# Unread products on TensorE, and another order of weight splitting, in a vision tower with routed experts

### What does this kernel compute?

```python
# 576 tokens: 64 images of 9 patches; D 192, 12 heads of 8, 8 experts, 2 for each token, hidden 768
h = layernorm(layernorm(patches) @ W_proj + b_proj)            # patches: 576 x 4096
q = cos(layernorm(h)[..., :96]) * cos(theta)                   # queries, keys and values are one
h = h + (softmax(q @ q.T / sqrt(8)) @ q) @ W_combine.T         # 9 tokens of an image, per head
xf = layernorm(h)
logits = xf @ router_w.T
top_logits, top_idx = top_k(logits, 2); top_w = softmax(top_logits)
for e in range(8):
    w_e = sum(top_w * (top_idx == e), axis=-1)
    out = out + (silu(xf @ Wg[e].T) * (xf @ Wu[e].T)) @ Wd[e].T * w_e[:, None]
h = h + out
```

### What does the change do?

TensorE gets `keep_busy`: bf16 products of 128x512 whose result nobody reads, 75 of them between the parts of attention, routing and just before the first rows are turned for the chunks. They wait for nothing of their own, and write to banks whose contents are not in use at that place. Twelve more pieces (32 to 35 and 44 to 51) go to VectorE: four between the parts of attention, eight in the steps of the first four chunks. ScalarE's rounding runs up to six pieces earlier. GpSimd does pieces up to 43 before the routing's index computation, and of the rest only 52 to 59, with the first `add_out` no longer behind eight pieces. The clearing of `qp` moves behind GpSimd's other constants.

```diff
-    VEC_PIECES = (60, 61, 62, 63)
+    VEC_PIECES = (32, 33, 34, 35, 44, 45, 46, 47, 48, 49, 50, 51, 60, 61, 62, 63)
...
-            load_pieces(2 * STAGES, 46)
+            load_pieces(2 * STAGES, 50)
...
-            g.memset(qp[:, :, :, :], 1.0)
...
+            g.memset(qp[:, :, :, :], 1.0)
...
-            rests(0, 10)
+            rests(0, 13)
             square_adds(3)
...
-            rests(10, 36)
+            rests(13, 40)
             low_parts(0)
-            rests(36, 38)
+            rests(40, 41)
             low_parts(1)
-            rests(38, 40)
+            rests(41, 44)
...
-            rests(40, 48)
             add_out(0)
-            rests(48, 50)
+            rests(52, 54)
             scatter_rows(0, 2)
             add_out(1)
-            rests(50, 52)
+            rests(54, 56)
             scatter_rows(2, 4)
             add_out(2)
-            rests(52, 54)
+            rests(56, 58)
             scatter_rows(4, 7)
+            rests(58, 60)
             add_out(3)
-            rests(54, 56)
             scatter_rows(7, 10)
-            rests(56, 60)
...
-            high_parts(24, 25)
+            high_parts(27, 29)
             weighed_out(0)
...
-            high_parts(31, 37)
+            high_parts(36, 42)
             rows(1)
             keep_h1(1)
             both_choices(1)
-            high_parts(37, 40)
+            high_parts(42, 45)
...
-            high_parts(40, 42)
+            high_parts(45, 48)
...
-                more = min(2 if r == 0 and c else 1, NP * E - high)
-                high_parts(high, high + more)
-                high += more
+                if n >= 2 and high < NP * E:
+                    high_parts(high, high + 1)
+                    high += 1
...
             weighed(2)
+            rests(32, 34)
             normed(0)
             weighed(3)
+            rests(34, 35)
             weighed(4)
+            rests(35, 36)
             normed(1)
...
+                if r != 1 and c < 4:
+                    rests(44 + 2 * c + r // 2, 45 + 2 * c + r // 2)
...
+            def keep_busy(bank, n):
+
+                for _ in range(n):
+                    mm(pcol(bank, 0, BANK), before[:, :], spread(ones_b[:, :].rearrange("p (o c) -> p o c", o=1), 1, BANK // P),
+                       start=True, stop=True)
...
             turn_queries(2)
+            keep_busy(3, 5)
             scores(0)
+            keep_busy(7, 8)
             scores(1)
             weigh(0)
+            keep_busy(7, 3)
             turn_back(0)
             scores(2)
             weigh(1)
+            keep_busy(7, 3)
             turn_back(1)
             weigh(2)
+            keep_busy(3, 3)
             turn_back(2)
+            keep_busy(3, 6)
...
             route(0)
+            keep_busy(6, 10)
             turn_normed(1)
+            keep_busy(6, 4)
             route(1)
+            keep_busy(6, 10)
...
+            keep_busy(4, 5)
             turn_rows(0)
+            keep_busy(4, 2)
```

More of the change, by code:

```diff
@@ L453, in _ @@
                              h1[0:rows, a:a + n, :]).then_inc(out_base, 16)
-            load_pieces(46, NP * E)
+            load_pieces(50, NP * E)
             sp.wait_ge(scattered, 16 * 2 * TILES)
@@ L748, in _ @@
             load_x(2)
-            squares(1, 0, NG)
-            high_parts(0, 5)
+            for j in range(NG):
+                squares(1, j, j + 1)
+                if j >= 3:
+                    high_parts(j - 3, j - 2)
+            high_parts(5, 7)
             sc.wait_ge(tok_done, 2)
@@ L755, in _ @@
                 squares(2, j, j + 1)
-                if 2 <= j < 7:
-                    high_parts(3 + j, 4 + j)
+                if j in (3, 5, 7):
+                    high_parts(7 + j // 2 - 1, 7 + j // 2)
             theta_angle = [ps[0:TOK, 4 * BANK + i * Q:4 * BANK + (i + 1) * Q] for i in range(2)]
             cosine(0, ctheta[0:TOK, :], theta_angle[1], theta_angle[0])
-            high_parts(10, 12)
+            high_parts(10, 13)
             squares(3, 0, 3)
@@ L764, in _ @@
                 squares(3, j, j + 1)
-                if j < 6:
-                    high_parts(9 + j, 10 + j)
-            high_parts(15, 16)
+                high_parts(10 + j, 11 + j)
             squares(4, 0, 3)
-            high_parts(16, 17)
+            high_parts(18, 20)
             cosine_of(0)
             squares(4, 3, NG)
-            high_parts(17, 24)
+            high_parts(20, 26)
             turned(0)
@@ L775, in _ @@
             turned(2)
+            high_parts(26, 27)
             attend(0)
-            high_parts(24, 25)
+            high_parts(27, 29)
             weighed_out(0)
             attend(1)
-            high_parts(25, 26)
+            high_parts(29, 31)
             weighed_out(1)
             attend(2)
-            high_parts(26, 27)
+            cosine_of(1)
             weighed_out(2)
-            high_parts(27, 28)
-            cosine_of(1)
             turned(3)
@@ L792, in _ @@
             attend(3)
-            high_parts(28, 29)
+            high_parts(31, 33)
             weighed_out(3)
             attend(4)
-            high_parts(29, 30)
+            high_parts(33, 35)
             weighed_out(4)
-            high_parts(30, 31)
+            high_parts(35, 36)
             outputs(3)
@@ L844, in _ @@
             rows_high(0)
-            high = 42
+            high = 48
             for n in range(NSTEP):
@@ L1326, in _ @@
             turn_outputs(2)
+            keep_busy(3, 3)
             scores(3)
             project(0)
+            keep_busy(7, 6)
             scores(4)
             weigh(3)
+            keep_busy(7, 3)
             turn_back(3)
             weigh(4)
+            keep_busy(3, 3)
             turn_back(4)
+            keep_busy(3, 3)
             turn_outputs(3)
             turn_outputs(4)
+            keep_busy(3, 2)
             project(1)
```

### Where does the old version spend its time?

The page is one execution under the profiler, slowest core; times in us unless marked ns, Lnnn a source line. Parts: engine busy times, 40 slices in busy tenths (PEclk is TensorE's granted clock), DMA queues, the critical chain, the costliest instruction groups (busy, mean ns, idle before and its releaser), DMA issues.

```text
span 257.9 us, 4604 instructions
## 1 busy us (share of the span) xinstructions
PE 201.1 (78%) x1483; PEld 158.3 (61%) x1497; DVE 142.5 (55%) x409; ACT 126.8 (49%) x288; POOL 149.1 (58%) x195
## 2 busy tenths in 40 slices
PE   0599999899948778773399379987277999999970
PEld 0599999799936456553257155655145676767640
DVE  4999982797595026274034047767494455454530
ACT  0523582975793664286347065653343344444430
POOL 8696094599993301339648998989862122223322
PEclk9999999999965555555559959999989999999997
DMA  6999999951784221307610286544531112232122
GB/s 217 422 431 266 414 325 398 276 211 45 210 252 128 51 74 44 84 2 209 184 55 0 57 238 163 125 107 101 140 118 19 15 18 31 40 56 38 15 26 22
DMA packets 19088, 36.29 MB, mean 141 GB/s; under 512 B 3673, under 2 KB 9081, under 8 KB 18553
## 3 DMA queue, kind: packets, MB, share of 16 engines
q1 hardware_dynamic: 15689, 27.43, 34.3%
q0 software_dynamic: 2944, 2.76, 7.5%
q10 hardware_dynamic: 432, 5.80, 5.7%
HBM read 31.63 MB, written 4.36 MB: 140 GB/s over the span
## 4 chain that ended last, share of the span: by engine, by line
PE 31%; POOL 28%; DVE 12%; ACT 9%; DMA 9%; issue 8%; POOLq 1%; ACTq 0%; DVEq 0%
POOL experts L408 14%; DMA stage<-w_exp 8%; POOL experts L507 3%; PE ps L1404 3%; DVE ps L956 3%; PE ps L1250 3%; PE ps L1402 3%; POOL out L612 3%; PE ps L1407 3%; PE ps L1406 3%; PE ps L1414 3%; ACT experts L669 2%; ACT experts L700 2%; DVE experts L916 2%; PE ps L1428 2%
## 5 line engine op out<-in xcount | busy, mean ns | idle before, releaser
L408 POOL TENSOR_TENSOR experts<-stage,experts 128x528 bf16<-128x528 f32 x60 | 72.7, 1281 | 40.4 <-ACT experts L669 40.3
L1200 PE MATMUL ps<-experts 128*117 128x193 f32 (+1 forms) x320 | 56.4, 338 | 9.6 <-DVE experts L916 9.6
L1200 PEld LDWEIGHTS ps<-experts 128*117 128x117 f32 (+1 forms) x320 | 54.9, 188 | 9.9 <-issue 9.8
L1138 DVE TENSOR_TENSOR shared<-shared,ps 128x256 f32<-128x256 f32 x48 | 20.2, 420 | 62.8 <-ACT shared L817 62.8
L669 ACT CAST experts<-stage 128x528 f16<-128x528 f32 x64 | 38.5, 631 | 25.1 <-DMA stage<-w_exp 25.1
L817 ACT ACTIVATE shared<-ps 128x256 f32<-128x256 f32 x48 | 18.4, 384 | 32.6 <-PE ps L1407 32.5
L653 ACT ACTIVATE experts<-experts 128x468 f32<-128x468 f32 x40 | 22.8, 590 | 19.0 <-POOL experts L507 9.4
L1414 PE MATMUL ps<-ident,shared 128*128 128x128 f32 x96 | 19.6, 288 | 14.8 <-DVE shared L1138 14.7
L1414 PEld LDWEIGHTS ps<-ident,shared 128*128 128x128 f32 x96 | 13.1, 146 | 27.6 <-DVE shared L1138 19.9
L612 POOL DMA_INDIRECT out<-shared x8 | 12.4, 1550 | 29.7 <-ACT shared L842 27.0
L1428 PE MATMUL ps<-experts,shared 128*128 128x192 f16 (+1 forms) x96 | 24.0, 250 | 1.6 <-DVE shared L1143 1.6
(11 more groups left out here) (221 smaller groups left out, 357.0 us busy)
## 6 DMA issues: line engine op xcount, KB each, us to landing
stage<-w_exp SPq DMA_DIRECT2D x64, 264.0 KB, 3.1
experts<-x_t ACTq DMA_DIRECT2D x3, 1888.0 KB, 10.2
experts<-w_proj SPq DMA_DIRECT2D x4, 768.0 KB, 7.6
experts<-x_t SPq DMA_DIRECT2D x4, 472.0 KB, 8.2
experts<-x_t SPq DMA_DIRECT2D x1, 1888.0 KB, 14.7
slot_x<-experts SPq DMA_DIRECT2D x1, 1032.0 KB, 15.9
shared<-slot_x SPq DMA_DIRECT2D x8, 129.0 KB, 2.3
out<-h SPq DMA_DIRECT2D x1, 351.0 KB
```

Source lines behind the costliest of these rows:

```text
L408: ops.tensor_tensor(lo_w[:, to + EW:to + EW + PW], stage[:, n % STAGES, :], hi_w[:, to:to + PW], ALU.subtract).then_inc(split_pool if on_p ...
L1200: last = mm(dst, xbuf[:, t % 2, k, 0:m], gw[:, k, :], start=k == 0, stop=k == KT - 1)
```

### How fast was the old version?

| what | before |
|---|---|
| median of 3 runs | 261.39 us |
| the profiled execution | 259.68 us, span 257.9 us |
| mean granted TensorE clock | 0.854 |
| PE, DVE, ACT, POOL busy | 201.1, 142.5, 126.8, 149.1 us |
| PE share of the chain that ended last | 31% |
| POOL share of that chain | 28% |
| weight rests on POOL | 60 pieces, 72.7 us |
| weight rests on DVE | 4 pieces |

### Faster or slower?

New time over old: 0.931, so faster.

The changed kernel takes 242.75 us, the median of 4 runs (242.31 to 243.7), against 261.3 us before: a ratio of 0.931 with a 95% interval of 0.925 to 0.937. Faster, as forecast, and within 1 us of the forecast. Later runs used other chips, so each is given with its own ratio to the kernel before on the same chip. Some runs of a kernel fall in a slower state, and the ratios are those of the fast runs alone.

A forecast was written before the change was run, and what follows sets the result against it. The prediction took GpSimd's weight splitting to bound the kernel in the chunks. It summed 261.4 - 13 (chunks) - 6 (ahead of them) to about 242 us, 8 times in 10 within 234 to 252 us.

The forecast's parts named there:

- the main cause: In the chunks: GpSimd's weight splitting binds the kernel; taking twelve of its twenty late pieces away removes some 14 us.
- 13 us won in the chunks: In the chunks: some of the 19 us of waiting goes, counted as 12 to 14 us won.
- 6 us ahead of them: Before the chunks: fuller clock and earlier low parts together start the first chunk 5 to 7 us earlier.
- GpSimd's path: Index computation to last scatter: eight pieces, four adds, ten scatters, about 30 us instead of 40; limits the first overflow chunk.
- 19 us of waiting: First eight chunks: 69 us from 128.6 us where 50 would do, so about 19 us are waiting.
- The clock: Before the chunks: fillers bring the full clock instead of 0.50 in most of attention, counted as 5 us.
- The strongest way to a slower kernel: Clock stays at half, 75 fillers take 32 us, contended VectorE pieces eat GpSimd's gain: about 264 us; slower by over 1%: 0.05.
- GpSimd's low parts: Before the chunks: they come behind four pieces instead of five, then one instead of two: 2 us, partly the clock's time.
- VectorE's room: In the chunks: VectorE does a piece in 0.7 us undisturbed, once 3.35 us, and has room for more.

### Why was the prediction right, and where two errors met?

The forecast was 242 us and the kernel took 242.75 us. The direction and the main cause were foreseen; that it came within 1 us is luck. The sum was 13 us won in the chunks and 6 us ahead of them. The measured split of the gain was different: 14.9 us in the chunks (116.6 to 101.7 us between the first and the last `Silu`, ScalarE's activation in each step of the chunks) and 1.0 us ahead of them (130.9 to 129.9 us). The two profiled spans differ by 16.0 us, the medians by 18.5 us. The missing 2.5 us have no place of their own: the profiled run of the kernel before lies 1.7 us below its median of 261.39 us, and that of the changed kernel 1.0 us above its own.

**The main cause: GpSimd was relieved of weight splitting while the chunks run.** This was predicted, and GpSimd's path was sized well. Before, GpSimd had 20 pieces left when the index computation was over, and its scatters and adds stood between them; after, it had eight. The forecast gave 30 us instead of 40 from there to the last scatter; by the timelines it was 30.8 us (146.6 to 177.4 us) instead of 40.4 us (144.2 to 184.6 us). With the new order and no unread products the kernel took 246.2 us, a ratio of 0.9425 to the kernel before, out of 0.931 for the whole change. The time from the first to the last `Silu` falls with the number of these late pieces on GpSimd: 116.6 us with 20, before the change; 106.8 and 108.0 us with eight of the twelve given back, ahead of GpSimd's first add or behind it (249 us for the kernel, ratios 0.955 and 0.958); 101.7 us with eight, as changed; 94.0 us with none (234.95 us, 0.903). So eight of the twelve are worth 5 to 6 of the 14.9 us, by their load and not by their place to the first add. The other 9 us belong to the rest of the new order: four more pieces ahead of the index computation, ScalarE's rounding and the loads up to six pieces earlier, and the places between the scatters. No run separates these.

**What the chunks wait for was read wrong, and their waiting was put too low.** The forecast took 197.5 us for the start of the first overflow chunk (the ninth), eight chunks of 6.24 us behind it and 19 us of waiting ahead of it, and the last scatter for what would limit that chunk. In the trace of the kernel before, the product at 197.51 us is the first of the eighth chunk. TensorE had stood still for 1.59 us in front of it, and VectorE's subtraction for the last of the 64 pieces, which that chunk needs, ended at 197.41 us. The first `Silu` of the overflow chunks comes at 204.71 us, and from there to the last is 42.8 us; after the change it is 188.79 us and again 42.8 us. So all of the 14.9 us is won in the first eight chunks, 73.8 us before and 58.9 us after. At the overflow chunks' pace (42.8 us for 23 steps) their 24 steps would take 44.7 us, an estimate, so some 29 us were waiting. What ends the last wait is a piece and not a scatter, in both kernels: the last piece is split 15.9 us earlier, and TensorE does not wait for the scattered rows there. It does, for 3.28 us, only with eight pieces given back ahead of the add. The forecast's 13 us is near the measured 14.9 us all the same, since it counted the load of the pieces that hold up GpSimd.

**The clock was predicted right in kind and too small in size.** The forecast counted 5 us of TensorE work saved. With the unread products alone in the kernel before, the granted clock is 1.00 from 75 to 115 us where it was 0.50, the first chunk starts 8.1 us earlier and the kernel takes 253.9 us, a ratio of 0.973, 7.5 us less. The strongest way to a slower kernel, that the products run at half clock and push the real work back, did not come about. (There are 79 products and not the 75 that the forecast counted; at its own 0.43 us each they would have taken 34 us and not 32.)

**The step that failed is the 6 us ahead of the chunks**, and in it the assumption that the new places of the pieces only help there. It counted 5 us for the clock and 2 us, partly the same time, for GpSimd's low parts (what rounding leaves of the token rows, needed before a chunk's rows are turned), which stand behind fewer pieces. It did not follow the four pieces that VectorE got in attention. Two of them stand ahead of the first normalisation in VectorE's program, and ScalarE rounds them only behind the exponentials of tiles 3 and 4. In the changed kernel VectorE waits 6.19 us and then 2.45 us for ScalarE there and starts the normalisation at 99.4 us, 5.9 us after the projection was done. In the kernel before the same line started at 98.25 us at half clock. With the new order alone, at half clock, the normalisation is 5.9 us behind the projection as well (96.7 to 102.7 us), so the new place costs this with and without the products; with them the wait takes clock, too: TensorE stands still for 3.89 us, and the granted clock is 0.67 from 105 to 115 us. With the four pieces moved behind the normalisation the first chunk starts at 122.9 us instead of 129.9 us, the granted clock is 1.00 up to 115 us, and the kernel takes 237.1 us, ratio 0.909; with the four given back to GpSimd it is the same, 236.1 us, ratio 0.905. The order alone makes the start of the chunks 2.1 us later than before the change.

So the total was hit by luck: the front's 6 us came out as 1 us, the chunks gave 2 us more than counted, and the medians lie 2.5 us further apart than the spans. Had the four pieces been placed well, the forecast would have been too high by 5 us.

**VectorE's room was judged from busy time.** The forecast saw one piece of 3.35 us and called it contention that VectorE could bear. In the changed kernel a piece beside two of GpSimd's took 3.65 us against 0.70 us, and held the stage buffer, the load behind it (3.08 us on the chain) and ScalarE's next rounding. GpSimd paid, too: beside VectorE's pieces its index computation took 14.8 us, against 11.9 us before the change. With no pieces on GpSimd in the chunks, VectorE's late pieces took 0.70 us in the median, the chunks 94.0 us instead of 101.7 us, and the kernel 234.95 us, ratio 0.903. That run ends the collisions between pieces and takes eight more from GpSimd at once, and the two are not separated. The change left as much in the chunks as it lost in front of them.

### What carries over to other kernels?

When a faster stage does not bring the next one forward, look at what the next engine's program has in front of it: here filler work, put in where an engine seemed idle, waited for a producer that came later than the real work's own input. Put such work behind the latency-bound operation, and only where its input is long ready. Split work of the same kind between VectorE and GpSimd in time, not only in number: with eight pieces left on GpSimd beside VectorE's, a piece on VectorE took up to 3.65 us; with none left, at most 1.20 us. And before a time is read off a chain, look at which chunk it belongs to and what it waited for: here the product that opened a stretch was that of the chunk before.

### What was not expected of the hardware?

The granted clock does not follow the busy share here. From 95 to 105 us the kernel before has TensorE busy for 8.61 of 10 us with attention's small products, at a granted 0.50 throughout (1.2 GHz). With the unread products alone added, 28 of the 79 in the stretch from 75 to 95 us, that stretch has 16.67 of 20 us busy instead of 13.99, and a granted 1.00 (2.4 GHz) instead of 0.50.

```profile
75.00:95.00 20.00, 13.99 (x170) 10.26 (x170) 7.63 (x35) 11.42 (x20) 7.01 (x6) 0.50 0.39 112
75.00:95.00 20.00, 16.67 (x252) 10.51 (x254) 9.54 (x42) 13.71 (x21) 7.82 (x7) 1.00 0.38 109
```

The Trainium skill, "TensorE: Matmul & The Clock Gate", section "What's actually happening", says that the throttled state is the default and that activity releases it; the second row agrees. The stretch from 95 to 105 us before the change does not, if activity is taken for time recorded as busy: 86% of it is busy at 0.50.

In these traces a VectorE operation with both operands in SBUF is held up by GpSimd's, one with an operand in PSUM is not: 3.65 us instead of 0.70 us and 2.61 us instead of 0.81 us, against 0.42 us for the gating beside the same pair. The Trainium skill, "SBUF — State Buffer", section "Who interferes with whom", says this of VectorE instructions with two SBUF inputs against GpSimd instructions that read SBUF, and the trace agrees. The holding up goes both ways: GpSimd's first operation of the index computation took 0.57 us beside a piece on VectorE and 0.20 us where there was none. By the starts in the trace (147.72 us on VectorE, 147.88 us on GpSimd) VectorE's operation came first and still ended after both of GpSimd's; why GpSimd's second did not let it in between was not tried.
